# First two stages of a four-layer graph kernel: float32 matmuls in halves of the array in place of split operands

### What does this kernel compute?

```python
x = _layernorm(x + _L0_gnn_ref(x, adj, embedding, weight, bias))
x = _layernorm(x + _L1_gnn_ref(x, 0, net_params, adj))
x = _layernorm(x + _L2_gnn_ref(x, adj, Wh, bh, W_out, b_out))
x = _layernorm(x + _L3_gnn_ref(x, H, adj, 64, W, W_ind, ...))
```

```python
w = einsum('nd,dkio->nkio', embedding, weight); b = einsum('nd,do->no', embedding, bias)
out = einsum('bnki,nkio->bno', x_g, w) + b
```

### Which lines change?

The splits of the first two stages go. `diffuse` becomes the form of L891: 16 float32 matmuls of 64 stationary columns, with the even chunks of output nodes in the upper and the odd ones in the lower 64 partitions of the result. Four transposes turn such a result to nodes on partitions; the turned result itself is the stationary operand of the node-weight products, over 64 rows, in one row half of the array for even and in the other for odd chunks. x is turned at the start for order 0, and T2 is computed on turned tiles, so that no transposes stand in the loop over chunks. This loop goes over four pairs of chunks, with two `wide`-sized outputs for each. VectorE's multiplication and sum are as before. The two scratch tiles that lay in the adjacency's rows become tiles of their own.

The turned embedding and the bias are loaded behind the second chunk of the transposed adjacency, and the bias products stand behind the third chunk's matmuls. The wait for the weights now covers three transfers. The rows of `adj` are loaded at the end of the first stage's queue and no longer in the second stage. There, the result is copied by ScalarE in one piece, VectorE copies nothing of it, the products with the layer's weights go in row halves, relu is shared by ScalarE and VectorE, and degree sums are parted three and five in place of four and four.

```diff
-def diffuse(nc, k, pe, z, out, ready=None):
-    for mc in range(k.NC):
-        if ready is not None:
-            pe.wait_ge(ready, mc + 1)
-        for a in (k.at_hi, k.at_lo):
-            for half in range(k.N // 512):
-                cols = slice(half * 512, (half + 1) * 512)
-                last = nc.tensor.matmul(out[:, cols], z[:, mc, :, :].rearrange("p s f -> p (s f)"), a[:, mc, cols],
-                                        start=mc == 0 and a is k.at_hi, stop=mc == k.NC - 1 and a is k.at_lo)
+def half_rows(t):
+    return slice(t * 64, (t + 1) * 64)
+
+def own_columns(row, t):
+    return row.rearrange("p (j t n) -> p t j n", t=2, n=P)[:, t, :, :]
+
+def diffuse(nc, k, z, out, chunks):
+    for c in chunks:
+        for t in range(2):
+            last = nc.tensor.matmul(out[half_rows(t), :].rearrange("p (j n) -> p j n", n=P), z[:, c, :], own_columns(k.at[:, c, :], t),
+                                    start=c == 0, stop=c == k.NC - 1)
     return last
...
                 for c in range(NC):
-                    sp.dma_start(at_raw[:, c, :], adjT[c * P:(c + 1) * P, :]).then_inc(adj_loaded[c], 16)
+                    sp.dma_start(k.at[:, c, :], adjT[c * P:(c + 1) * P, :]).then_inc(adj_loaded[c], 16)
+                    if c == 1:
+                        sp.dma_start(embT[:, :], embT_dram).then_inc(bias_loaded, 16)
+                        sp.dma_start(bias_sb[:, :], bias).then_inc(bias_loaded, 16)
...
                 constants(sp)
+                for c in range(NC):
+                    sp.dma_start(k.adj[:, c, :], adj[c * P:(c + 1) * P, :]).then_inc(k.adj_loaded[c], 16)
...
+                def times_weights(j, orders):
+                    for i in orders:
+                        for col in range(CH):
+                            cols = slice(col * 512, (col + 1) * 512)
+                            for t in range(2):
+                                last = nc.tensor.matmul(y[j % 2][t][:, cols], turned_orders[i][half_rows(t), j * P:(j + 1) * P], w_raw[half_rows(t), i, cols],
+                                                        start=i == 0, stop=i == K - 1)
+                    return last
+
+                pe.wait_ge(ident_ready, 1)
+                pe.wait_ge(x_loaded, 16)
+                for j in range(G):
+                    last = nc.tensor.transpose(k.wide[0][:, turned_at(j)], k.xn[:, 2 * j:2 * j + 2, 0, :].rearrange("p c f -> p (c f)"), k.ident[:, :])
+                last.then_inc(x_turned, 1)
+                for c in range(NC):
+                    pe.wait_ge(adj_loaded[c], 16)
+                    last = diffuse(nc, k, xn, prod[0], range(c, c + 1))
+                    if c == 2:
+                        pe.wait_ge(bias_loaded, 32)
+                        for b in range(NC):
+                            nbias = nc.tensor.matmul(k.wide[1][:, b * O:(b + 1) * O], embT[:, b * P:(b + 1) * P], bias_sb[:, :], start=True, stop=True)
+                        nbias.then_inc(nbias_ready, 1)
+                last.then_inc(prod_ready, 1)
+
+                pe.wait_ge(cheb1T_ready, 1)
+                for j in range(G):
+                    last = nc.tensor.transpose(k.pair[:, turned_at(j)], turned_orders[1][:, j * P:(j + 1) * P], k.ident[:, :])
+                last.then_inc(cheb1_turned, 1)
+                pe.wait_ge(w_loaded, 16 * 3)
+                pe.wait_ge(xT_act, 1)
+                pe.wait_ge(xT_dve, 1)
+                pe.wait_ge(bias_added, 1)
+                times_weights(0, (0,))
+                pe.wait_ge(cheb1_act, 1)
+                pe.wait_ge(cheb1_dve, 1)
+                diffuse(nc, k, cheb1, prod[1], range(NC)).then_inc(prod_ready, 1)
+                times_weights(0, (1,))
+                pe.wait_ge(cheb2T_ready, 1)
+                times_weights(0, (2,)).then_inc(y_ready, 1)
+                for j in range(1, G):
+                    if j >= 2:
+                        pe.wait_ge(y_read, 2 * (j - 1))
+                    times_weights(j, range(K)).then_inc(y_ready, 1)
...
                 for l in range(L):
-                    pe.wait_ge(lo_ready, l + 1)
-                    diffuse(nc, k, pe, z, k.wide[l]).then_inc(prod_ready, 1)
+                    if l == 1:
+                        pe.wait_ge(z_act, 1)
+                        pe.wait_ge(z_dve, 1)
+                    diffuse(nc, k, x if l == 0 else z, k.wide[0][:, l * 512:(l + 1) * 512], range(NC)).then_inc(prod_ready, 1)
                     pe.wait_ge(w_loaded, 32)
-                    pe.wait_ge(copied_act, l + 1)
-                    pe.wait_ge(copied_dve, l + 1)
-                    for c in range(NC):
-                        last = nc.tensor.matmul(mixed_bank[l][:, c * F:(c + 1) * F], aggT[:, c * P:(c + 1) * P], w2[:, l, :], start=True, stop=True)
+                    pe.wait_ge(aggT_ready, l + 1)
+                    for j in range(G):
+                        for t in range(2):
+                            last = nc.tensor.matmul(mixed_at[t][:, j * F:(j + 1) * F], aggT[half_rows(t), j * P:(j + 1) * P], w2[half_rows(t), l, :], start=True, stop=True)
                     last.then_inc(mixed, 1)
...
-                add_up_degrees(range(NC // 2)).then_inc(const_step, 1)
-                dve.wait_ge(prod_ready, 1)
-                nc.vector.tensor_copy(aggT[:, H2:N], k.wide[0][:, H2:N]).then_inc(copied_dve, 1)
...
+                add_up_degrees(range(3)).then_inc(const_step, 1)
+                dve.wait_ge(mixed, 1)
+                nc.vector.tensor_scalar(own_chunks(z[:, :, :], 1), by_chunk(mixed_at[1]), 0.0, None, ALU.max).then_inc(z_dve, 1)
+                add_up_degrees(range(3, NC)).then_inc(const_step, 1)
```

More of the change, by code:

```diff
@@ L106, in _ @@
             def _(pe):
-                def fold(i):
-                    pe.wait_ge(copied_act, i + 1)
-                    pe.wait_ge(copied_dve, i + 1)
-                    for c in range(NC):
-                        last = nc.tensor.matmul(folded[i][:, c * F:(c + 1) * F], prodT[i][:, c * P:(c + 1) * P], k.fold[:, :], start=True, stop=True)
-                    last.then_inc(fold_ready, 1)
-                pe.wait_ge(const_ready, 1)
-                pe.wait_ge(lo_ready, 1)
-                diffuse(nc, k, pe, z[0], prod[0], ready=at_lo_ready).then_inc(prod_ready, 1)
@@ L119, in _ @@
-                fold(0)
-                pe.wait_ge(w_loaded, 16 * 5)
-                for c in range(NC):
-                    last = nc.tensor.matmul(k.pair[:, c * O:(c + 1) * O], embT[:, c * P:(c + 1) * P], bias_sb[:, :], start=True, stop=True)
-                last.then_inc(nbias_ready, 1)
-                pe.wait_ge(lo_ready, 2)
-                diffuse(nc, k, pe, z[1], prod[1]).then_inc(prod_ready, 1)
-                def turn(c, orders):
-                    for i in orders:
-                        last = nc.tensor.transpose(tpos[c % 2][:, i * P:(i + 1) * P], f32(z[i][:, c, :, :]).rearrange("p s f -> p (s f)"), k.ident[:, :])
-                    return last
@@ L133, in times_weights @@
-                def times_weights(c, orders):
-                    for i in orders:
-                        for part in range(2):
-                            for j in range(CH):
-                                last = nc.tensor.matmul(k.wide[c % 2][:, j * 512:(j + 1) * 512], stat[c % 2][:, i, :],
-                                                        w_split[:, i, part, j * 512:(j + 1) * 512], start=i + part == 0, stop=i == K - 1 and part == 1)
-                    return last
-                pe.wait_ge(bias_added, 1)
@@ L195, in _ @@
+                nc.scalar.activation(turned_orders[0][:, 0:Q], k.wide[0][:, 0:Q], ACT.Copy).then_inc(xT_act, 1)
+                act.wait_ge(prod_ready, 1)
+                nc.scalar.activation(turned_orders[1][:, :], prod[0], ACT.Copy).then_inc(cheb1T_ready, 1)
+                act.wait_ge(cheb1_turned, 1)
+                nc.scalar.activation(rows(cheb1[:, 0:G, :]), k.pair[:, 0:Q], ACT.Copy).then_inc(cheb1_act, 1)
             @block.vector
@@ new lines, in _ @@
+                nc.vector.tensor_copy(turned_orders[0][:, Q:2 * Q], k.wide[0][:, 512:512 + Q]).then_inc(xT_dve, 1)
+                dve.wait_ge(nbias_ready, 1)
+                nc.vector.tensor_tensor(rows(x_biased[:, :, :]), rows(xn), k.wide[1][:, 0:NC * O], ALU.add).then_inc(bias_added, 1)
+                dve.wait_ge(cheb1_turned, 1)
+                nc.vector.tensor_copy(rows(cheb1[:, G:NC, :]), k.pair[:, 512:512 + Q]).then_inc(cheb1_dve, 1)
+                dve.wait_ge(prod_ready, 2)
+                nc.vector.scalar_tensor_tensor(out=turned_orders[2][:, :], in0=prod[1], scalar=2.0, in1=turned_orders[0][:, :], op0=ALU.mult, op1=ALU.subtract).then_inc(cheb2T_ready, 1)
@@ L323, in _ @@
                 nc.vector.reciprocal(k.rdeg[:, :], degree[:, :]).then_inc(rdeg_step, 1)
[L324 to L325 removed]
                 dve.wait_ge(mixed, 2)
[L328 removed]
+                for t in range(2):
```

(2 more changed lines are left out.)

156 lines of the change are left out of this document (38 added, 118 removed).

### What did one profiled run look like?

The page is one execution under the profiler, slowest core; times in us unless marked ns, Lnnn a source line. Parts: engine busy times, 40 slices in busy tenths (PEclk is TensorE's granted clock), DMA queues, the critical chain, the costliest instruction groups (busy, mean ns, idle before and its releaser), DMA issues. The chain is left out here.

```text
span 552.2 us, 6760 instructions; the slowest of 8 cores (541.5 to 552.2 us)
## 1 busy us (share of the span) xinstructions
PE 459.8 (83%) x2526; PEld 252.1 (46%) x2526; DVE 398.6 (72%) x526; ACT 299.9 (54%) x455; POOL 92.5 (17%) x53
## 2 busy tenths in 40 slices
PE   2599957838799999999999999876766879999982
PEld 1377845622455454545454545442452433343322
DVE  2532876436999797979888888517936689999954
ACT  2421120032787677776776777623733287889831
POOL 1000000000000000000000000000003058799950
PEclk9859987766999999999999999987995889999995
DMA  7962007204000000000000000000004000000000
GB/s 209 227 117 69 0 1 221 88 1 153 0 1 2 1 0 1 2 0 2 1 1 0 2 2 1 0 1 0 1 1 153 1 1 0 1 0 1 1 0 19
DMA packets 13615, 17.70 MB, mean 32 GB/s; under 512 B 8960, under 2 KB 10240, under 8 KB 13456
## 3 DMA queue, kind: packets, MB, share of 16 engines
q1 hardware_dynamic: 13584, 17.28, 11.5%
HBM read 17.02 MB, written 0.26 MB: 31 GB/s over the span
## 5 line engine op out<-in xcount | busy, mean ns | idle before, releaser
L665 DVE TENSOR_TENSOR l_scaled_scores<-wide,adj_rows 128x1024 f32<-128x1024 f32 x72 | 88.0, 1222 | 22.0 <-PE wide L478 21.3
L598 ACT ACTIVATE l_probs<-l_probs,l_neg_max 128x1024 f32<-128x1024 f32 x72 | 82.8, 1150 | 33.4 <-DVE l_neg_max L677 33.4
L609 ACT ACTIVATE l_probs_t<-pair 128x512 f32<-128x512 f32 x144 | 77.8, 592 | 31.6 <-PE pair L490 31.4
L490 PE MATMUL pair<-ident,l_probs 128*128 128x128 f32 x576 | 78.2, 279 | 16.5 <-ACT l_probs_t L609 8.7
L677 DVE CUSTOM_DVE_ANT_0 l_probs<-l_scaled_scores,l_probs 128x1024 f32<-128x1024 f32 x72 | 87.7, 1218 | 0.1
L490 PEld LDWEIGHTS pair<-ident,l_probs 128*128 128x128 f32 x576 | 61.6, 140 | 55.6 <-ACT l_probs L598 30.3
L478 PE MATMUL wide<-l_keys,l_xt 64*128 64x512 f32 x256 | 73.5, 655 | 0.7 <-ACT l_keys L637 0.7
L503 PE MATMUL spare<-l_probs_t,xn 128*64 128x256 f32 x480 | 65.1, 392 | 0.0
L672 DVE TENSOR_SCALAR l_probs<-l_scaled_scores 128x1024 f32<-128x1024 f32 x72 | 53.1, 738 | 7.6 <-PE pair L490 7.6
L503 PEld LDWEIGHTS spare<-l_probs_t,xn 128*64 128x64 f32 x480 | 29.1, 136 | 47.6 <-issue 33.7
L1166 DVE SCALAR_TENSOR_TENSOR adj_rows<-l_hT,l_agg_e,wide 128x1024 f32<-128x1024 f32 x32 | 40.8, 1278 | 2.4 <-PE wide L954 1.7
(11 more groups left out here) (258 smaller groups left out, 611.7 us busy)
## 6 DMA issues: line engine op xcount, KB each, us to landing
adj_rows<-in_adjT SPq DMA_DIRECT2D x8, 512.0 KB, 12.4
adj_rows<-in_adj SPq DMA_DIRECT2D x8, 512.0 KB, 9.8
adjT_early<-in_adjT SPq DMA_DIRECT2D x1, 2048.0 KB, 8.0
l_adjT_late<-in_adjT SPq DMA_DIRECT2D x1, 2048.0 KB, 7.7
l_w_raw<-in_weight SPq DMA_DIRECT2D x2, 768.0 KB, 20.9
l_whT<-in_WhT SPq DMA_DIRECT2D x2, 256.0 KB, 8.3
l_wh<-in_Wh SPq DMA_DIRECT2D x2, 256.0 KB, 5.0
l_maskT<-in_HT SPq DMA_DIRECT2D x2, 256.0 KB, 3.7
```

Of the source, the lines that this page charges most:

```text
L490: last = nc.tensor.transpose(k.pair[:, mc * P:(mc + 1) * P], a.probs[q % 3][:, mc * P:(mc + 1) * P], k.ident[:, :])
L598: nc.scalar.activation(a.probs[q % 3][:, :], a.probs[q % 3][:, :], ACT.Exp, bias=a.neg_max[:, col:col + 1], scale=-1.0, accum_out=a.sums[: ...
L609: nc.scalar.activation(a.probs_t[n % 2][:, h * G:(h + 1) * G, turned_columns(c)], turned_block[:, h * G:(h + 1) * G, :], ACT.Copy).then_in ...
L665: nc.vector.tensor_tensor(by_parity(a.scaled_scores[q % 2][:, :]), by_parity(k.wide[q % 2][:, :]), adj_by_parity(q % NC), ALU.mult).then_i ...
```

### How long did it take before?

| | us |
|---|---|
| median of 3 runs | 553.56 (553.37 to 554.54) |
| the profiled execution | 553.95 |
| span of its slowest core (4) | 552.2 |
| spans of the eight cores | 544.9, 547.6, 545.5, 544.5, 552.2, 542.9, 549.5, 541.5 |
| node weights, core 4 | 0 to 77.1 |
| first layer norm, core 4 | 77.4 to 82.3 |
| second stage, core 4 | 82.5 to 113.9 |

### Faster or slower?

Run time went down by 4.4%.

The changed kernel took 529.40 us, the kernel before 553.46 beside it. The ratio is 0.9564, with a 95% interval of 0.9532 to 0.9596: faster by 4.0 to 4.7%. Forecast were 534.0 and a range of 529 to 542. The profiled execution took 528.38 us.

A forecast was written before the change was run, and what follows sets the result against it. Barriers part the stages, so each costs what its own last engine takes. Node weights 11.7 and second stage 7.9 make 19.6 off the profiled 553.95, 534.35; the median being 0.4 lower, 534.0, range 529 to 542.

The forecast's parts named there:

- (3): Node weights: TensorE waits for the weights until 29.5, bounds 28.7 and 33.0; copies and transposes hide behind this.
- Rival B: Node weights: the weights land late, at 33.0 instead of 29.5, giving 537.5 us; 12 in 100.
- (4): Node weights: order-0 products, cold, 3.7 us to 33.2; second diffusion 0.7 us cold, the rest warm, to 40.6.
- rival A: Clock low longer: second stage's second diffusion 2.5 us, first stage's up to 1.5; 536.5 to 538; 25 in 100.
- (5), (6): Node weights: orders 1 and 2, 1.75 us each, first pair at 44.1; three more times 5.2; end 65.4, before 77.13.
- step (8): Second stage: one ScalarE copy, 0.65; VectorE's copy and TensorE's 3.2 us idle gone; products keep 2.0; to 12.75.
- (7): Second stage, first diffusion: no split ahead of TensorE, 4.5 us cold, then warm; end at 9.6, before 11.2.
- rival C: Everything warm: order-0 pairs 1.75, weights at 28.7: 531.3; second stage's first diffusion warming earlier: 529; 12 in 100.
- (10): Second stage's end: copy, products, two additions of 0.4 each; at 23.5 where it was 31.4, 7.9 us less.
- (9): Second stage, second diffusion: clock stays up over the short waits, 7.1 us to 19.9; 2.5 more if it falls back.
- rival D: Diffusions and node weights: the array's two halves don't run side by side, 40 us more, 574; 4 in 100.
- E: Diffusions: weight loads of column halves add to the matmuls, 4.4 us each, 13 to 15 back: 548; 3 in 100.

The follow-up runs named there:

- Experiment 2: Changed kernel with the node weights' second diffusion ahead of the wait for the weights and the order-0 products: 527.13 us, ratio 0.9541.
- experiment 9: Changed kernel with three useless matmuls in the last head of every attention iteration: 527.84 us, ratio 0.9538.
- experiment 11: Changed kernel with the node weights' second diffusion ahead of the weights' wait, plus useless matmuls in the attention alone: 525.46 us, ratio 0.9494.
- experiment 4: Changed kernel with the eight transfers of the adjacency's rows back at the start of the second stage: 536.96 us, ratio 0.9708.
- experiment 10: Changed kernel with the adjacency's rows loaded at the second stage's start, plus useless matmuls in the attention: 533.77 us, ratio 0.9676.
- Experiment 5: Changed kernel with row-half products reordered: both columns of one half first in the node weights, four products of one half first in the second stage: 533.77 us.
- experiment 6: Kernel before with VectorE's copy in the second stage ahead of its degree sums, three of four sums moved behind the next relu: 550.24 us, ratio 0.9927.
- experiment 3: Changed kernel in which TensorE waits for the two weight transfers only and VectorE for the embedding: 530.58 us, ratio 0.9597.
- experiment 8: Changed kernel with the node weights' second diffusion ahead of the weights' wait, and useless matmuls in TensorE's idle stretches (node weights, first layer norm, attention): 524.2 us.
- Experiment 1: Changed kernel with all eight matmuls of one column half before the other's in three diffusions, instead of taking turns: 547.84 us, ratio 0.991.
- experiment 7: Kernel before with useless matmuls in TensorE's idle stretches at the end of the attention's heads: 550.96 us, ratio 0.9938.

### Why was the prediction right, and where its steps were off?

The forecast lay 4.6 us (0.9%) above the measured time. Its mechanism held: diffusions and products in halves at the forecast price, and the waits gone. One term was mis-sized, one was put at nothing that was not, and one argument holds in less than it claims. By its steps, on core 4's clock times:

- **(1), (2)** The first diffusion ended at 23.9, not 26.2, the operand was ready at 26.2, not 28.3. Both are hidden by (3). (The prediction reads eight matmuls behind the last split of the kernel before; the trace has four records there, from 26.70 to 28.45. Nothing rests on it.)
- **(3)** The wait for the weights ended at 28.44 (28.21 on core 0, 27.4 to 29.7 over the eight), one us ahead of the value taken (29.5) and just below the lower bound (28.7). The stall of SP's queue, 18.4 us on core 0, fell on the transfer behind the embedding. Rival B did not occur. Experiment 2 shows what the wait and the cold products behind it cost in this stage: 4.3 us (5.0 between experiments 9 and 11).
- **(4)** Order 0 took 3.79 at 1.2 GHz, as forecast (3.7). A clock of 1.2 GHz inside the node-weight products was also named as a sign of being wrong; it occurred only where this step has it. The second diffusion took 8.2 on core 4 and 7.45 on core 0, where 7.4 was forecast, and ended at 40.4 (forecast 40.6). The 0.8 more on core 4 is a part of rival A's second half.
- **(5), (6)** First pair of chunks complete at 44.0 (44.1), the groups of six pairs at 0.86 a pair, end of the stage at 65.1 (65.4): 12.0 gained, 11.7 forecast. Not all of that is the float32 halves. The bias products stood on TensorE's path for 3.67 us before; they now take 1.99 while the adjacency still arrives (12.79 on core 0). No run separates this share.
- **The moved transfers** were costed at nothing, and in the node weights they cost nothing (issued from 39.2 to 44.5 us on core 0). But step (8) gave the whole stall of 3.2 us to the copy that is gone. Experiments 4 and 10 show that with late rows it comes back in the relu's place, on four of eight cores in experiment 10. The early rows are part of that gain: without them the whole is 5.9 us longer.
- **(7)** 9.1 us of diffusion with a cold start on core 0, and 8.7 to 9.2 on the six cores like it, as forecast (9.5). On cores 1 and 4 the clock was up from the start: 7.09. That is rival C's second half on two cores.
- **(8), (10): the mis-sized term.** The sixteen products with the layer's weights kept, by the prediction, their 2.0 us. They took 1.11: they are row halves now, two side by side. Experiment 5 takes the neighbours apart (1.57), experiment 6 shows the undivided ones at 1.97; what part of the last 0.40 is the shorter rows, and what the few neighbours left, no run separates. The step counted their instructions and missed their new shape. Twice 0.9 is 1.8 us. With the 2.4 of (7) on core 4 it makes, to 0.1, the 4.1 us by which the second stage beat its forecast on core 4 (12.0 against 7.9). (The terms of step (10) add up to 23.4, not 23.5.) So this stage took 19.4 to 21.5 us, below the 23 to 26 that were to show the mechanism on every core.
- **(9)** Held on every core: 7.09 us. The first half of rival A did not occur. It depends on the cold start that step (7) assumes. In the seven kernels with early rows and alternating halves (the changed one and experiments 2, 3, 5, 8, 9 and 11), none of the 28 cores whose first diffusion began cold fell back before the second. Of the 28 whose first diffusion ran at the full clock, 6 did (cores 2 and 5 of experiment 2, core 0 of experiment 3, cores 1, 2 and 4 of experiment 8), behind the same waits of 0.78 and 0.61 us. That cost 1.7 us (8.75 to 8.78 for 7.09), not the 2.5 of the rival. So the argument of the step, that a stretch like this keeps the clock, is too strong by itself. The changed kernel had only two such cores, 1 and 4.
- **Rivals D and E.** Experiment 1 is rival D for the diffusions alone, 12.26 instead of 7.09. E, by which the loads of the column halves would be added, forecast 32 x 0.136 = 4.4 us more for a diffusion; the 7.09 us are the 8 x 0.86 + 0.22 of the sum, with 32 loads of 0.14 us in them, and leave no room for it. The rule behind E, that a weight load overlaps matmuls in flight only when it goes to another group of rows, is that of the Trainium skill, "TensorE: Matmul & The Clock Gate", Part 3: Packing small matmuls. The measurement disagrees with it for this form.

By sum: 19.6 forecast, 24.0 measured on core 4's changed stages, 19.1 on the mean core's, 24.1 on the median of the runs. That the mean core's figure lies so near the forecast is luck: the forecast was for core 4, and the mis-sized products are in the 19.1 too. The rest of the difference between mean and median is which core is the slowest. Before, core 4 had the longest node weights, a long wait for rows and a low clock in the attention all at once. The early rows took the second of these away, and the attention's 3.2 us on core 4 (1.7 on the mean) are the clock, which experiment 7 separates. Why the clock held there on all eight cores in the profiled execution of the changed kernel, and not in experiments 1 to 5, is open: the instructions are the same.

### What carries over to other kernels?

A diffusion of float32 matmuls with 64 stationary columns costs no more than the split form at full width (7.09 against 7.3 us), if two column halves alternate in the queue; then the split, its subtraction and its folding are free to go. Price every product whose operands a change turns into halves, the small ones too. On a program over several cores ask first how the spans are spread: what removes the slowest core's own bad luck (a wait for a transfer, a clock that falls) counts until the next core is the slowest, and a mean core's gain is not what the time shows.

### What did the runs show that was not expected?

- The attention takes one of three durations on a core, about 290.9, 292.2 to 293.1 or about 294.0 us, in the kernel before and in the experiments alike, and with a few useless matmuls in its waits 290.6 to 290.9 on all cores (experiments 7 to 11). Around the same wait of 1.3 us the clock fell on core 4 of the kernel before and not on core 4 of the changed one, and where it fell the next groups of matmuls ran at half speed (1.98 for 1.08 us).
- What is so won is partly given back: in experiment 9 five cores took 133.8 to 134.4 in the rest, where the changed kernel has 132.7 on most. Why is open.
- A cold start can move: where the first diffusion of the second stage ran at the full clock, the second one began at the lower one on 6 of 28 cores. Matmuls added ahead of the first (experiment 8) gave all eight cores the full clock there, and three of them lost it behind.
- Matmuls for the two halves need not be neighbours to overlap: t, t, t', t' costs nothing and four matmuls of one half in a row, with 64 columns each, make 1.57 of 1.11 (experiment 5); eight in a row with 512 columns make 12.26 of 7.09 (experiment 1, where only about four records around the border pair).
